# Last stage of a graph-attention and quantised feed-forward kernel: pieces set further behind their producers, ScalarE opening and closing the product sums, products in two groups of 24

**Trace summary.** One profiled execution on the slowest core, in us unless ns is written; L12 is line 12 of the kernel. 1 busy time (PEld: TensorE's weight loads), 2 busy tenths in 40 slices (PEclk: granted clock), 3 DMA queues, 4 the chain that ended last, 5 costly groups with the idle time before them and its releaser, 6 DMA issues.

```text
span 1689.7 us, 34595 instructions
## 1 busy us (share of the span) xinstructions
PE 1137.6 (67%) x12435; PEld 608.7 (36%) x12435; DVE 1033.3 (61%) x2474; ACT 628.4 (37%) x860; POOL 699.6 (41%) x668
## 2 busy tenths in 40 slices
PE   7995666878998656666666666666666666655655
PEld 5782323434443233333333333333333333333322
DVE  7988456767944446565666665566566666666542
ACT  3665535763355413233223222233333333333331
POOL 1004534342155465454455544445455445444300
PEclk9997779988998757767777776677677777767767
DMA  5873544433362587787877776777777777776500
GB/s 223 291 264 70 168 169 152 135 111 113 142 221 68 204 271 227 254 258 237 263 238 256 231 241 218 225 244 236 224 251 236 232 233 240 241 241 218 148 19 18
DMA packets 126464, 339.27 MB, mean 201 GB/s; under 512 B 33173, under 2 KB 46501, under 8 KB 126042
## 3 DMA queue, kind: packets, MB, share of 16 engines
q0 software_dynamic: 75104, 211.45, 39.5%
q1 hardware_dynamic: 47834, 124.73, 21.7%
q10 hardware_dynamic: 3360, 0.91, 0.2%
HBM read 331.05 MB, written 56.04 MB: 229 GB/s over the span
## 4 chain that ended last, share of the span: by engine, by line
PE 30%; DVE 20%; issue 6%; DVEq 5%; DMA 2%; ACT 1%; another core or an unknown queue 1%; POOL 0%; POOLq 0%; ACTq 0%
PE fmm_ps L2047 18%; PE sum_ps L2024 8%; DVE acc L1853 5%; DVEq L1848 4%; PE ftr_ps L2036 3%; DVE tables L1839 2%; DVE acc L1903 2%; DVE fscale L1896 2%; DVE xqT L1907 2%; PE sum_ps L2027 1%; DMA xg<-d_xp,tables 1%; DVE xr L1880 1%; DVE acc L1899 1%; DVE fstats L1882 1%
## 5 line engine op out<-in xcount | busy, mean ns | idle before, releaser
L1853 DVE TENSOR_TENSOR acc<-sum_ps,acc 128x258 f32 x488 | 207.8, 426 | 384.6 <-PE sum_ps L2027 263.6
L1810 POOL DMA_INDIRECT xg<-d_xp,tables x301 | 313.7, 1042 | 307.3 <-PE sum_ps L2027 240.0
L2047 PE MATMUL fmm_ps<-wdT,xqT 128*128 128x512 f16 x1200 | 338.5, 420 | 61.3 <-DVE xqT L1907 54.4
L1960 ACT ACTIVATE own_row<-acc,ratio 32x256 f32<-32x256 f32 x392 | 197.9, 505 | 366.4 <-DVEq L1874 307.4
L1596 PE MATMUL xp_ps<-acc 128*128 128x512 f16 x1152 | 286.5, 399 | 26.0 <-issue 17.5
L2024 PE MATMUL sum_ps<-xg,tables 128*32 128x256 f16 x3684 | 206.2, 333 | 133.2 <-DVE acc L1853 51.8
L1810 POOL DMA_INDIRECT acc<-d_xp,tables x176 | 182.9, 1039 | 172.2 <-PE sum_ps L2027 129.9
L2047 PEld LDWEIGHTS fmm_ps<-wdT,xqT 128*128 128x128 f16 x1200 | 106.2, 104 | 199.6 <-DVE xqT L1907 60.6
L2024 PEld LDWEIGHTS sum_ps<-xg,tables 128*32 128x32 f16 x3684 | 89.0, 107 | 242.0 <-issue 174.0
L1596 PEld LDWEIGHTS xp_ps<-acc 128*128 128x128 f16 x1152 | 112.0, 101 | 165.8 <-issue 51.4
L2024 PE MATMUL sum_ps<-acc,tables 128*32 128x256 f16 x2172 | 116.7, 317 | 60.4 <-DVE acc L1853 36.9
(11 more groups left out here) (339 smaller groups left out, 1582.1 us busy)
## 6 DMA issues: line engine op xcount, KB each, us to landing
d_xnT<-acc SPq DMA_DIRECT2D x25, 512.0 KB, 3.5
wdT<-in_x_dram SPq DMA_DIRECT2D x24, 512.0 KB, 4.9
acc<-d_xnT SPq DMA_DIRECT2D x24, 512.0 KB
d_xp<-acc SPq DMA_DIRECT2D x24, 512.0 KB
d_own<-acc SPq DMA_DIRECT2D x24, 512.0 KB
own_row<-d_own SPq DMA_DIRECT2D x96, 128.0 KB
tables<-d_lo SPq DMA_DIRECT2D x33, 320.0 KB
xr<-in_x_dram SPq DMA_DIRECT2D x16, 512.0 KB
```

The costliest lines, as they stand in the source:

```text
L1810: nc.gpsimd.indirect_dma_start(out=xg[j].rearrange("p a n -> p (a n)"), out_offset=None, in_=d_xp, in_offset=bass.IndirectOffsetOnAxis(ap= ...
L1853: nc.vector.tensor_tensor(out=to, in0=sum_ps[k % SB][:, 0:AW], in1=to, op=ALU.add).then_inc(added, 1)
L1960: last = nc.scalar.activation(own_row[q * WIN:(q + 1) * WIN, h * C:(h + 1) * C], sums[rows, r * TILE_WINS + q, 0:C], ACT.Relu, scale=ratio ...
L2047: last = nc.tensor.matmul(mm_ps[:, cols], xqT[:, a, c, :], wdT[:, c, b, cols], start=False, stop=(c == KC - 1 and a == 1), skip_group_chec ...
```

**Starting point.**

| | us |
|---|---|
| median of three runs (1680.55 to 1684.18) | 1682.49 |
| profiled execution, own time | 1691.52 |
| its span in the trace | 1689.7 |
| PE busy | 1137.6 (67%) |
| DVE busy | 1033.3 (61%) |
| GpSimd busy | 699.6 (41%) |
| ScalarE busy | 628.4 (37%) |

**Computes.**

```python
x = x + gnn(layernorm(x))            # per node: softmax-weighted sum of projected rows, + bias, relu
x = x + ffn(layernorm(x))

def ffn(x, weight, bias):            # 3125 x 1024, weight 1024 x 1024
    xq, xs = mx_quantize(x)          # blocks of 32: scale = max|x| / 7.5, rounded to the FP6 E2M3 grid
    wq, ws = mx_quantize(weight)
    return (xq * xs) @ (wq * ws).T + bias
```

**Modification.** The pieces of a tile are set at later slots, and some are split: mix and move into two halves, x1 from its statistics, scales from the multiplication that puts the values on the grid. The own rows get two buffers, the ring of gather buffers one less. Weights are made one slot at a time, four slots ahead. ScalarE opens a tile's product sum with the residual row (scaled) in place of the bias, and closes it with one scaled copy, in place of DVE's scaled addition. The bias is split once, at the start, into three bfloat16 parts and enters each product sum by two more matmuls. The 48 products of a tile come in two groups of 24, at two even slot numbers. ScalarE's order is rewritten accordingly, and SyncE stores a tile one tile later.

```diff
-TURN_AT, MULTIPLY_AT = 16, 18
-RING = 6
+TURN_AT, MULTIPLY_AT = 28, 34
+RING = 5
...
-    CHUNK = 5
-    MIX_AT, X1_AT, ROOT_AT, SCALE_AT, RESCALE_AT, LOW_AT, FINAL_AT = 1, 9, 11, 13, 15, 18, 30
-    AHEAD = 2
+    CHUNK = 24
+    MIX_AT, MIX_B_AT, X1_AT, STATS_AT, ROOT_AT, SCALE_AT, GRID_AT, RESCALE_AT, LOW_AT = 1, 2, 14, 15, 17, 19, 20, 23, 30
+    AHEAD = 4
-    BEGIN = READY[0:LAST] + [READY[LAST] + X1_AT + 1]
+    BEGIN = READY[0:LAST] + [READY[LAST] + 5]
...
-        own_row = sb("own_row", [P, D])
+        own_row = [sb(f"own_row{j}", [P, D]) for j in range(2)]
-        bias_row = sb("fbias_row", [P, D])
+        bias_parts = sb("fbias_parts", [P, D], BF16)
+        bias_ones = sb("fbias_ones", [P, P], BF16)
...
+        halves = lambda r: ((0, 2), (2, 4)) if r < LAST else ((0, 2), (2, 2))
+        mixes = lambda r: 2 * r + sum(b > a for a, b in halves(r))
...
             for r in range(TILES):
-                if r + 1 < TILES:
-                    load_own(r + 1)
-                if r >= 1:
-                    store(r - 1)
-                if r + 2 < TILES:
-                    load_x(r + 2)
+                if r >= 2:
+                    store(r - 2)
+                if r + 2 < TILES:
+                    load_own(r + 2)
+                if 1 <= r and r + 1 < TILES:
+                    load_x(r + 1)
...
+            def mix_half(r, half):
+                for q in range(*halves(r)[half]):
...
             def x1(r):
...
+            def spreads(r):
...
             def scales(r):
...
+            def to_grid(r):
...
-            def final(r):
-                dve.wait_ge(mm_done, OPENED + r + 1)
-                nc.vector.scalar_tensor_tensor(out=xr[r % 3], in0=mm_ps[:, :], scalar=out_scale[:, :], in1=xr[r % 3],
-                                               op0=ALU.mult, op1=ALU.add).then_inc(final_ready, 1)
-
-            steps = [(FINAL_AT, final), (LOW_AT, low), (RESCALE_AT, rescale), (SCALE_AT, scales), (ROOT_AT, root), (X1_AT, x1), (MIX_AT, mix)]
+            def split_bias():
+                high, middle = (xqT[:, a, :, :].rearrange("p c n -> p (c n)").bitcast(BF16) for a in range(2))
+                rest_of = own_row[1][:, :]
+                own.link(nc.vector.tensor_scalar(bias_scale[:, :], wd_scale[:, :], ROW_SCALE, None, ALU.mult))
+                nc.vector.memset(bias_parts[:, :], 0.0)
+                nc.vector.memset(bias_ones[:, :], 1.0)
+                dve.wait_ge(own_in[1], 16)
+                own.link(nc.vector.tensor_scalar(rest_of, rest_of, bias_scale[:, :], None, ALU.mult))
+                own.link(nc.vector.tensor_copy(high, rest_of))
+                own.link(nc.vector.tensor_tensor(out=rest_of, in0=rest_of, in1=high, op=ALU.subtract))
+                own.link(nc.vector.tensor_copy(middle, rest_of))
+                own.link(nc.vector.tensor_tensor(out=rest_of, in0=rest_of, in1=middle, op=ALU.subtract))
+                nc.vector.tensor_copy(bias_parts[0:1, :], high[0:1, :])
+                nc.vector.tensor_copy(bias_parts[32:33, :], middle[32:33, :])
+                nc.vector.tensor_copy(bias_parts[64:65, :], rest_of[64:65, :]).then_inc(cleared, 1)
+
+            steps = [(LOW_AT, low), (RESCALE_AT, rescale), (GRID_AT, to_grid), (SCALE_AT, scales), (ROOT_AT, root),
+                     (STATS_AT, spreads), (X1_AT, x1), (MIX_B_AT, mix_rest), (MIX_AT, mix)]
             due = [(pieces(at), do) for at, do in steps]
-            nc.vector.tensor_scalar(out_scale[:, :], wd_inverse[:, :], 1.0 / ROW_SCALE, None, ALU.mult)
-            nc.vector.tensor_scalar(bias_scale[:, :], wd_scale[:, :], ROW_SCALE, None, ALU.mult)
             one_hots(0)
-            for p in range(AHEAD):
-                weights(p)
+            one_hots(1)
+            for k in range(AHEAD):
+                weights(k)
             nc.vector.memset(flat[:, CLEAR[0][0]:CLEAR[0][1]], 0.0).then_inc(cleared, 1)
+            split_bias()
+            dve.wait_ge(cleared, 4)
+            w = window_of(0)
             for k in range(SLOTS_ALL):
-                if k % PAIR == 0:
-                    p = k // PAIR + AHEAD
-                    if p % 2 == 0 and p // 2 * HOTS < SLOTS_ALL:
-                        one_hots(p // 2)
-                    if p * PAIR < SLOTS_ALL:
-                        weights(p)
-                if k == 0:
-                    dve.wait_ge(cleared, 3)
-                add(k)
+                add(k, w)
+                if k + 1 < SLOTS_ALL:
+                    w = window_of(k + 1)
+                soon = k + AHEAD
+                if soon < SLOTS_ALL:
+                    if soon % HOTS == 0 and soon + HOTS < SLOTS_ALL:
+                        one_hots(soon // HOTS + 1)
+                    weights(soon)
                 for turns, do in due:
                     for r in turns.get(k + 1, ()):
                         do(r)
-            for k in range(SLOTS_ALL + 1, BEGIN[LAST] + FINAL_AT + 1):
+            for k in range(SLOTS_ALL + 1, BEGIN[LAST] + LOW_AT + 1):
                 for turns, do in due:
                     for r in turns.get(k, ()):
                         do(r)
...
-            def move(r):
-                act.wait_ge(mixed, r + 1)
-                for q in range(wins(r)):
+            def move(r, half):
+                act.wait_ge(mixed, mixes(r))
+                for q in range(*halves(r)[half]):
                     for h in range(HEADS):
                         rows = slice(h * WIN, (h + 1) * WIN)
-                        last = nc.scalar.activation(own_row[q * WIN:(q + 1) * WIN, h * C:(h + 1) * C],
+                        last = nc.scalar.activation(own_row[r % 2][q * WIN:(q + 1) * WIN, h * C:(h + 1) * C],
                                                     sums[rows, r * TILE_WINS + q, 0:C], ACT.Relu, scale=ratio[r % 2][rows, q:q + 1])
                 last.then_inc(moved, 1)
...
-            def set_bias(r):
+            def open_product(r):
+                act.wait_ge(x1_ready, r + 1)
                 if r == 0:
-                    act.wait_ge(const_in, 16)
                     act.wait_ge(mm_done, 1)
                 else:
                     act.wait_ge(final_ready, r)
-                nc.scalar.activation(mm_ps[:, :], bias_row[:, :], ACT.Copy, scale=bias_scale[:, :]).then_inc(bias_set, 1)
+                nc.scalar.activation(mm_ps[:, :], xr[r % 3], ACT.Copy, scale=in_scale[:, :]).then_inc(opened, 1)
+
+            def final(r):
+                act.wait_ge(mm_done, OPENED + r + 1)
+                nc.scalar.activation(xr[r % 3], mm_ps[:, :], ACT.Copy, scale=out_scale[:, :]).then_inc(final_ready, 1)
...
-            for r in range(TILES):
-                move(r)
+            for r in range(LAST):
+                move(r, 0)
+                if r >= 1:
+                    high(r - 1)
+                if r >= 2:
+                    final(r - 2)
+                if r >= 1:
+                    open_product(r - 1)
+                move(r, 1)
+                if r == LAST - 1:
+                    move(LAST, 0)
                 deviation(r)
                 norm(r)
+                if r == LAST - 1:
+                    deviation(LAST)
                 grid(r)
-                if r == LAST:
-                    high(r)
-                    set_bias(r)
-                else:
-                    set_bias(r)
-                    high(r)
+            norm(LAST)
+            final(LAST - 2)
+            open_product(LAST - 1)
+            high(LAST - 1)
+            grid(LAST)
+            high(LAST)
+            final(LAST - 1)
+            open_product(LAST)
+            final(LAST)
 
...
             def products(r, first, behind):
                 if first == 0:
+                    if r == 0:
+                        pe.wait_ge(cleared, 4)
                     pe.wait_ge(low_ready, r + 1)
-                    pe.wait_ge(bias_set, r + 1)
+                    pe.wait_ge(opened, r + 1)
+                    for half in range(2):
+                        cols = slice(half * 512, (half + 1) * 512)
+                        nc.tensor.matmul(mm_ps[:, cols], bias_ones[:, :], bias_parts[:, cols], start=False, stop=False, skip_group_check=True)
                 for c, a, b, half in every[first:behind]:
                     cols = slice(half * 512, (half + 1) * 512)
                     last = nc.tensor.matmul(mm_ps[:, cols], xqT[:, a, c, :], wdT[:, c, b, cols],
             chunks = {}
             for r in range(TILES):
                 for n in range(0, len(every), CHUNK):
-                    chunks.setdefault(BEGIN[r] + MULTIPLY_AT + n // CHUNK, []).append((r, n, n + CHUNK))
+                    at = -(-(READY[r] + MULTIPLY_AT) // PAIR) + n // CHUNK + (-(-len(every) // CHUNK) if r == LAST else 0)
+                    chunks.setdefault(PAIR * at, []).append((r, n, n + CHUNK))
```

More of the change, by code:

```diff
@@ L1696, in gather_and_finish @@
         bias_scale = sb("bias_scale", [P, 1])
+        in_scale = sb("fin_scale", [P, 1])
         stats = sb("fstats", [P, 2, 6])
```

(79 more changed lines are left out.)

**After the run.** Faster: a run takes 4.7% less time than it did.

The changed kernel takes 1605.38 us (median of ten runs, 1599.69 to 1609.78) against 1683.34 us for the kernel before in the same ten rounds: a ratio of 0.9533, 95% interval 0.9504 to 0.9562, or 78 us less. The forecast was 1563 us.

A forecast was written before the change was run, and what follows sets the result against it. The prediction held that the order of DVE and PE, taking turns, bounds the last stage, as neither engine fills it. 193 - 21 - 45 - 8 = 119 us off 1682 gave 1563 us, 8 times in 10 between 1500 and 1635.

The forecast's parts named there:

- distances: no idle PE before transposes and products: Last stage: transposes five slots behind their rescaled input, products four behind the low half, fill most of 8.4 us a tile: 193 us.
- groups of 24, DVE's additions running dry: Last stage: a group outlasts the four sum buffers between PE and DVE's additions; 2 us a tile of empty DVE, 45 us.
- the rest: Costs outside distances and groups: two more products a tile, 21 us, and splitting the bias into three parts, 8 us.
- two more products: Each tile's product sum on PE: two added products at up to 0.46 us each, 0.9 us a tile, 21 us lost.
- The start pays 8 us for splitting the bias: Ahead of the first addition: splitting the bias into three parts takes about seven full-row operations, 8 us lost.
- DVE loses 1.28 us a tile of closing addition: End of each tile: the closing addition, 1.28 us, moves from DVE to ScalarE, which is a third busy.
- The tail is even: Kernel's end: products of three tiles instead of two and a bit, but chains of the last two interleaved; counted as even.
- The way to the other side: Last stage: both groups at the low rate, 22 us a tile; tile grows 2 us, end near 1730 us; slower: 0.12.

**Why the forecast of 1563 us came out at 1605 us.**

The direction and the range (1500 to 1635 us) held. The main cause of the gain is the one forecast: PE's transposes and products no longer stand right behind the DVE pieces that feed them. With only those two distances put back the kernel took 1778.65 us, 165 us more (ratio to the kernel before 1.0513 in place of 0.9533); where the products stood at five to a slot, the same edit cost 140 us. The gain is 78 us because the groups of 24, set in the same change, gave much of it back: with the products five to a slot and all else as changed the kernel took 1526.2 us, ratio 0.902.

Laid out as steps from the kernel before, each as a difference of measured ratios times 1683 us:

| step | forecast, us | measured, us |
|---|---|---|
| distances: no idle PE before transposes and products | -193 | -140 |
| groups of 24, DVE's additions running dry | +45 | +86 |
| the rest: two more products, bias split, closing and opening on ScalarE, split and later pieces, weights four slots ahead, one ring buffer less | +29 (21 + 8) | -25 |
| sum | -119 | -79 |

Taken in the other order, the groups first and at the short distances, the groups cost 111 us and the distances bring 165.

That the sum came within 42 us is in part luck. The distances brought 53 us less than forecast and the groups cost 41 us more, and 54 us the other way came from a rest that was forecast as a loss and was a gain.

- *PE idles 8.4 us a tile (20.3 slots of 128 edges) before transposes and products, and slots will fill it.* The waits did vanish: from 700 to 1500 us, PE's idle time before the transposes went from 109.4 to 0.0 us, before the products from 42.5 to 1.7 us. The step was mis-sized: the whole idle time was counted as gain, 193 us, and it was worth 140 us, 6.1 us a tile over 23 tiles. The rest came back under another line. Between two kernels that differ in the distances alone, products five to a slot in both, PE's wait for DVE at these two places fell from 8.4 to 0.1 us a tile and PE's wait for the weights that DVE makes rose from 2.7 to 5.1 us. With the groups it is 9.4 us. Making the weights six slots ahead in place of four gave 1612.36 us, no change: the wait went over to DVE's additions (75.7 of 700 us) and to time for which the trace names no cause (80.1), so its name didn't say what to change.
- *The groups cost 2 us a tile.* The mechanism was right and the size was not: 86 us, 3.6 us a tile. The forecast let about 3 us of pieces lie beside the first group. In the tile whose groups run from 1117 to 1130 us, a single piece, x1 (the sum with the kernel's input, 1.22 us), runs beside it; the statistics are due one slot later, behind an addition whose slot stands behind the group. DVE waits 3.33 us for the slot behind the first group and 2.31 us for the one behind the second. Over all, DVE's wait behind PE is 9.0 us a tile with the groups and 4.5 us without, while PE's busy time stays at 27.1 and 26.6 us a tile. With groups of ten at every second slot the kernel took 1510.4 us, ratio 0.8943, so shorter groups, spread over more slots, cost nothing; which of the two matters no run separates.
- *The start pays 8 us for splitting the bias.* It paid nothing: the split is 7.0 us of DVE, from 577.7 to 584.7 us, and most of it lies where DVE used to wait 5.88 us for the first slot. The first additions of the kernel before and of the changed one:

```profile
586.00 0.43 DVE L1853 TENSOR_TENSOR acc<-sum_ps,acc 128x258 f32 x1 [5.88 <-PE sum_ps L2027]
```

```profile
585.87 0.43 DVE L1863 TENSOR_TENSOR acc<-sum_ps,acc 128x258 f32 x1 [1.13 <-issue]
```

- *DVE loses 1.28 us a tile of closing addition.* Named and left out of the sum. With the closing copy back on DVE the kernel took 1624.85 us, 13 us more (0.9608 against 0.9533). The other 12 us of the rest weren't measured apart, and the two additional products (17.8 us of PE in 18 tiles of the trace, near the forecast 0.9 us a tile) weren't either: what made the rest a gain is open.
- *The tail is even.* Nearly: it is 79.4 us from the start of the last addition to the end, against 76.4 us.
- *The way to the other side, both groups at the low rate and the stage near 1730 us,* did not come. From 700 to 1400 us 835 products of the changed kernel took 207.4 us, 0.25 us each, or 12 us a tile in place of 22. In the tile from 1117 to 1130 us the first group ran at 6.71 / 24 = 0.28 us a product with a granted clock of 0.77, the second at 5.29 / 24 = 0.22 us with 1.00, the level of 2.4 GHz. The kernel before ran the first five products of a tile, at 1130.39 us, at 0.46 us with 0.50, the level of 1.2 GHz, after 18 us (1112 to 1130) of which PE was busy 6.48. The Trainium skill, "TensorE: Matmul & The Clock Gate", section "Wait — 56ns, not 53.3ns?", states 426.7 ns and 215.7 ns from one matmul of 512 columns to the next at the two levels; the trace agrees with both to within 10%.

**What to carry to other kernels.**

When two engines feed each other in program order, set a consumer some slots behind its producer: here that was worth 140 to 165 us, against 13 us for a row of work taken off DVE. But compare the block that one engine then runs without a hand-over with the work that lies ready for the other: groups of ten products (2.3 to 3.7 us each) cost nothing against five products to a slot, groups of 24 (5.3 to 6.9 us) cost 86 to 99 us. An idle time that vanishes from one line need not all be gain: of 8.4 us a tile, 2.4 came back as a wait for weights. And test the name of such a wait before believing it: weights made earlier changed the name and not the time.

**What the runs showed of the hardware.**

The granted clock changed with the order of the work: over 700 to 1400 us it was 0.73 before, 0.74 with the groups of 24, 0.70 with short distances and groups, 0.82 with five products to a slot, and 0.80 with groups of ten, the fastest of them. GpSimd's gathers hardly held PE directly: PE waited 4.2 us of 700 for them in the changed kernel, and 6.6 us with five to a slot, where all transfers together moved 286 GB/s in place of 259.

In the changed kernel DVE's additions also wait 36.7 us of 700 for something that the trace calls remote (14.4 us before); a gather of GpSimd stood for about as long at the same moment, 1118.4 to 1120.0 us. What it is wasn't tried.

A fifth sum buffer would be the plain way to let PE run further ahead. The Trainium skill, "PSUM — Partial Sum Buffer", section "Specifications (TRN2)", gives 8 banks of 2 KiB to a partition, and four sum buffers of one bank and two tiles of 1024 fp32 fill them; no run here tried another division.
